# A three-part transformer layer on 8 cores: first macro tile scaled tile by tile, folds moved beside the delta rule, pairs of 1/std and split mixing in the second half

**Profile.** The page is one execution under the profiler, slowest core; times in us unless marked ns, Lnnn a source line. Parts: engine busy times, 40 slices in busy tenths (PEclk is TensorE's granted clock), DMA queues, the critical chain, the costliest instruction groups (busy, mean ns, idle before and its releaser), DMA issues.

```text
span 3514.0 us, 46276 instructions; the slowest of 8 cores (3496.7 to 3514.0 us)
## 1 busy us (share of the span) xinstructions
PE 3215.5 (92%) x16147; PEld 1503.6 (43%) x16466; DVE 2155.5 (61%) x2987; ACT 1295.6 (37%) x1695; POOL 249.6 (7%) x140
## 2 busy tenths in 40 slices
PE   5598988997999999999999987999999999999998
PEld 2243434443544444444444433444444444444443
DVE  4787888853454445444544346666666666666665
ACT  3365565663333333333333113333333333333332
POOL 2316317000000000000000000000000000000000
PEclk9799999998999999999999999999999999999999
DMA  9567768663212111211124732333333333333321
GB/s 203 173 206 210 222 210 230 190 168 112 49 37 61 37 49 37 61 37 49 37 49 84 151 77 45 83 84 83 84 85 84 84 84 84 84 84 84 84 67 59
DMA packets 480739, 351.53 MB, mean 100 GB/s; under 512 B 405376, under 2 KB 405376, under 8 KB 480512
## 3 DMA queue, kind: packets, MB, share of 16 engines
q1 hardware_dynamic: 462496, 306.53, 33.1%
q0 software_dynamic: 16288, 41.95, 5.7%
q10 hardware_dynamic: 1728, 0.08, 0.1%
HBM read 181.78 MB, written 88.08 MB: 77 GB/s over the span
## 4 chain that ended last, share of the span: by engine, by line
PE 66%; DVE 14%; issue 8%; DMA 6%; ACT 5%; SPq 1%; DVEq 0%; ACTq 0%; another core or an unknown queue 0%
PE PX L1439 6%; PE PW L1439 5%; PE PA L1432 4%; PE PTU L1432 4%; PE PB L1432 4%; PE PB L923 3%; PE PA L863 3%; PE PX L775 3%; PE PW L775 3%; DMA ln3T<-lnb 3%; PE PB L863 3%; DVE bnA L1573 3%; PE PA L923 3%; PE PW L287 2%; PE PX L287 2%
## 5 line engine op out<-in xcount | busy, mean ns | idle before, releaser
L287 PE MATMUL PW<-xkT,wk_s 128*128 128x512 bf16 x501 | 125.4, 391 | 53.3 <-DVE xkT L393 26.3
L1173 ACT ACTIVATE S_b<-S_f 128x1024 bf16<-128x1024 f32 x120 | 126.8, 1057 | 120.4 <-DVE S_f L1065 111.6
L1439 PE MATMUL PX<-xkh,wk_s 128*128 128x512 bf16 x508 | 133.7, 409 | 29.5 <-ACT r_sb L1745 29.3
L1439 PE MATMUL PW<-xkh,wk_s 128*128 128x512 bf16 x497 | 129.6, 403 | 33.8 <-ACT r_sb L1745 28.0
L1038 DVE SCALAR_TENSOR_TENSOR nb_Q<-cst,PW 128x512 bf16<-128x512 f32 x96 | 66.0, 687 | 151.9 <-PE PW L828 94.6
L923 PE MATMUL PA<-wt,khat 128*128 128x512 bf16 x482 | 126.7, 379 | 7.0 <-DVE S_f L1065 5.9
L1439 PE MATMUL PW<-bt,w_s 128*128 128x512 bf16 x497 | 121.4, 383 | 11.9 <-DMA bt<-lnb 11.1
L1055 DVE TENSOR_SCALAR wt<-ut,lr_c 128x1024 bf16<-128x1024 bf16 x64 | 31.1, 486 | 163.7 <-ACT ut L1167 163.7
L923 PE MATMUL PB<-wt,khat 128*128 128x512 bf16 x497 | 127.5, 379 | 0.8
L1065 DVE TENSOR_TENSOR S_f<-S_f,PA 128x1024 f32<-128x1024 f32 x56 | 68.1, 1216 | 93.8 <-PE PA L906 93.8
L1158 ACT ACTIVATE nb_MT<-PW 128x512 bf16<-128x512 f32 x96 | 57.2, 595 | 183.2 <-PE PW L839 183.2
(11 more groups left out here) (264 smaller groups left out, 6593.8 us busy)
## 6 DMA issues: line engine op xcount, KB each, us to landing
x0a<-X SPq DMA_DIRECT2D x64, 512.0 KB, 6.0
X1S<-x1b SPq DMA_DIRECT2D x64, 512.0 KB, 3.6
x1i<-X1S SPq DMA_DIRECT2D x64, 512.0 KB, 4.0
OUT<-x1i SPq DMA_DIRECT2D x64, 512.0 KB, 2.7
x0b<-X SPq DMA_DIRECT2D x15, 2048.0 KB, 10.7
A0N<-a0nb SPq DMA_DIRECT2D x64, 256.0 KB, 4.1
xtok<-A0N SPq DMA_DIRECT2D x16, 1024.0 KB, 5.5
pstg<-WG POOLq DMA_DIRECT2D x24, 512.0 KB, 7.1
```

What stands on the lines that cost most here:

```text
L287: i = pe.e.matmul(WX[dk % 2][:, :], wk_s[:, C * ck + 128 * dk:C * ck + 128 * (dk + 1)], XK[m % 2][:, 512 * ck:512 * (ck + 1)], start=(ck = ...
L1173: a.e.activation(out=S_b[:, C * ik:C * (ik + 1)], in_=S_f[:, C * ik:C * (ik + 1)], func=AF.Identity).then_inc(S.c_sb, 1)
L1439: i = pe.e.matmul(bank[:, :], w[:, C * ck + 128 * dk:C * ck + 128 * (dk + 1)], rhs[:, 512 * ck:512 * (ck + 1)], start=(ck == 0), stop=(ck ...
```

**Old kernel.**

| what | value |
|---|---|
| median of 3 runs | 3540.22 us (3525.41 to 3645.16) |
| profiled execution, its own time | 3515.5 us |
| its span, slowest core | 3514.0 us (8 cores: 3496.7 to 3514.0) |
| TensorE (PE) busy | 3215.5 us, 92% |
| VectorE (DVE) busy | 2155.5 us, 61% |
| ScalarE (ACT) busy | 1295.6 us, 37% |
| GpSimd (POOL) busy | 249.6 us, 7% |
| chain that ended last, by engine | PE 66%, DVE 14%, issue 8%, DMA 6%, ACT 5% |

**Task.**

```python
# x: (8, 8192, 1024) f32; C = 1024
def ffn(x, W_r, W_k, W_v, mu_r, mu_k):
    x_prev = concat([zeros(B, 1, C), x[:, :-1]], axis=1)
    xr = mu_r * x + (1 - mu_r) * x_prev
    xk = mu_k * x + (1 - mu_k) * x_prev
    return sigmoid(xr @ W_r.T) * (square(relu(xk @ W_k.T)) @ W_v.T)

def delta(x, ...):                       # layernorm is applied to x before
    q, k, v = split(x @ gates_w + gates_b, 3); lr = x @ lr_w + lr_b
    k = k / norm(k)
    A = tril(k @ k.T, -1) + I
    u = solve_triangular(A, v)
    y = (q @ k.T) @ (lr * u)
    return y @ out_w + out_b

x = x + 0.5 * ffn(layernorm(x), W_r, W_k, W_v, mu_r, mu_k)
a = x + delta(ln(x) * dn_g + dn_b, ...)
a = a + relu((ln(a) * mn_g + mn_b) @ w1 + b1) @ w2 + b2
x = x + a
x = x + 0.5 * ffn(layernorm(x), W_r, W_k, W_v, mu_r, mu_k)
```

**Patch.** In stage A the first macro tile gets 1/std, its bias and its scaling one tile at a time, two PSUM halves take its transposes in turn, k's products wait for one mixed block at a time, and its four r products precede its four v products; its sigmoids are kept in `x1b`. `x1mul` and the mixing of macro tile 1 alternate ahead of the additions and statistics. Loads and ScalarE's work for the first macro tiles are put in another order. Only the first of four folds stays in A; GpSimd does the other three after A's statistics, and stage C sums and adds them at macro tiles 4, 8 and 12. In stage B, `scales2` and `nb_2` work on pairs of tiles, the last two scaled tiles go to the free slot `BT` and not to `lnb2`, `mix_k` is split into halves, the second of which comes between the additions of the next turn, and ScalarE does three relus before `scales1(a, 1)`, and one sigmoid later.

```diff
@@ stage A, TensorE
-                pe.wait_ge(S.a_xk, 8 * (m + 1))
+                if m > 0:
+                    pe.wait_ge(S.a_xk, 8 * (m + 1))
...
                 for ck in range(NCT):
+                    pe.wait_ge(S.a_xk, 8 * m + ck + 1)
...
+                if m == 0:
+                    for j in range(4):
+                        r(0, j)
+                    for j in range(4):
+                        v(0, j)
+                    continue
                 for j in range(4):
                     r(m, j)
                     v(m, j)
-                    for i in range(4):
-                        if j == 1 and FOLD_AT[i] == m:
-                            fold(i, m)
+                    if j == 1 and m == FOLD_AT:
+                        fold(m)
@@ stage A, VectorE
             for j in range(4):
                 bn0(j)
                 ag0(j)
-            nb(0)
-            for j in range(4):
-                cp_ln(0, j)
+                if j >= 1:
+                    nb0(j - 1)
+                if j >= 2:
+                    cp_ln(0, j - 2)
+            nb0(3)
+            cp_ln(0, 2)
+            cp_ln(0, 3)
...
-            x1_tile(0, 0, False)
-            mix(1, range(3))
-            x1_tile(0, 1, False)
-            mix(1, range(3, 6))
-            x1_tile(0, 2, False)
-            mix(1, range(6, 8))
-            x1_tile(0, 3, False)
+            for j in range(4):
+                x1mul(j)
+                mix(1, range(2 * j, 2 * j + 2))
+            for j in range(4):
+                x1add(j)
+                bn1(j)
+                ag1(j)
...
+            nb(3)
+            x1_tile(1, 0, 4 < NM)
+            mix(2, range(4))
+            x1_tile(1, 1, 4 < NM)
+            mix(2, range(4, 8))
+            x1_tile(1, 2, 4 < NM)
+            x1_tile(1, 3, 4 < NM)
@@ stage A, ScalarE
+            a.e.activation(out=lgs[:, 8:9], in_=ccols[:, 0:1], func=AF.Ln)
             for j in range(4):
+                scale0(j)
                 norm0(0, j)
...
                 if m == 0:
+                    sig(0)
+                    sig(1)
                     scales(1)
                     norm0(1, 0)
                     norm0(1, 1)
+                    sig(2)
+                    norm0(1, 2)
+                    sig(3)
+                    norm0(1, 3)
+                elif m == 1:
+                    scales(2)
+                    norm0(2, 0)
+                    norm0(2, 1)
                     sig(0)
...
@@ stage A, SyncE's queue
             load_x(1)
-            load_xa(0)
             for j in range(4):
                 tr_ln(1, j)
-            if NM > 2:
-                load_x(2)
+            load_xa(0)
+            load_xa(1)
+            load_x(2)
...
-                if m == 0 and NM > 2:
+                if m == 0:
+                    load_x(3)
                     for j in range(4):
                         tr_ln(2, j)
@@ GpSimd
+                if n == NCT:
+                    p.wait_ge(S.a_st1, NT)
@@ stage C, TensorE and VectorE
+            def fold(m):
+                pe.wait_ge(S.c_M0, m + 1)
+                pe.wait_ge(S.p_acc, NCT * (FOLD_C[m] + 1))
+                for k in range(NCT):
+                    t = pe.e.matmul(PC[:, 256 + k:257 + k], pacc[:, 128 * k:128 * (k + 1)], one_c[:, :], start=True, stop=True)
+                t.then_inc(S.p_fold, 1)
...
+                v.e.tensor_add(dst[:, :], dst[:, :], PC[:, 256:264]).then_inc(S.p_cols, 1)
@@ stage B, VectorE
                 if a < NM:
                     a1_add(a, 0)
                     bn1(a, 0)
+                if f >= 0:
+                    mix_k(f, range(4, 6))
+                if a < NM:
                     a1_add(a, 1)
                     bn1(a, 1)
+                if f >= 0:
+                    mix_k(f, range(6, 8))
...
-                    for j in range(4):
+                    for j in range(3):
                         x2_add(a, j)
                         bn2(a, j)
-                    nb_2(a)
+                    x2_add(a, 3)
+                    nb_2(a, 0)
+                    bn2(a, 3)
+                    nb_2(a, 1)
                 if f >= 0:
                     t3(f, 1)
                     o_add(f, 1)
+                if a < NM:
+                    mix_k(a, range(4))
+                if f >= 0:
                     t3(f, 2)
                     o_add(f, 2)
-                if a < NM:
-                    mix_k(a, range(8))
@@ stage B, ScalarE
-                    k_relu(f, 0)
+                    for dk in range(3):
+                        k_relu(f, dk)
                 if a < NM:
                     scales1(a, 1)
                 if f >= 0:
-                    k_relu(f, 1)
+                    k_relu(f, 3)
                 if a < NM:
                     norm1(a, 2)
...
-                    scales2(a)
-                if f >= 0 and a == NM:
-                    sig(f, 1)
-                if a < NM:
+                    scales2(a, 0)
                     norm2(a, 0)
                     norm2(a, 1)
-                if f >= 0 and a < NM:
-                    sig(f, 1)
-                if a < NM:
+                    scales2(a, 1)
                     norm2(a, 2)
                     norm2(a, 3)
                 if f >= 0:
+                    sig(f, 1)
                     sig(f, 2)
                     sig(f, 3)
@@ stage B, SyncE's queue
                     x2_tr(a, 1)
                     x2_tr(a, 2)
+                    x2_tr(a, 3)
                 if f >= 0:
                     store(f, 1)
-                if a < NM:
-                    x2_tr(a, 3)
```

More of the change, by code:

```diff
@@ L240, in build @@
         NCST = len(COLN) - len(EARLY)
-        PREP = ([(W["WG"], 0, ck, dnb_c, None, None, 0) for ck in range(NCT)]
-                + [(W["WG"], C, ck, dnb_c, dng_c, WGS, 0) for ck in range(NCT)]
+        PREP = ([(W["WG"], C, ck, dnb_c, dng_c, WGS, 0) for ck in range(NCT)]
+                + [(W["WG"], 0, ck, dnb_c, None, None, 0) for ck in range(NCT)]
                 + [(W["WG"], 2 * C, ck, dnb_c, None, None, 0) for ck in range(NCT)]
                 + [(W["W1"], 0, ck, mnb_c, mng_c, WB["W1"], 0) for ck in range(NCT)])
-        FOLD_AT = [(NM - 4) * (i + 1) // 4 for i in range(4)]
+        FOLD_AT = min(3, NM - 2)
+        FOLD_C = {NM * i // 4: i for i in range(1, 4)}
         def transpose8(pe, dst, src):
@@ L256, in kq, with r_pair, v_pair, r_tile @@
             return t.rearrange("p (k t) -> p k t", t=n)
+        def r_pair(g):
+            return g % 3 if g < 4 else 2 * g % 3
+        def v_pair(g):
+            return (g + 1) % 3 if g < 4 else (2 * g + 1) % 3
+        def r_tile(g):
+            return x1b[:, C * g:C * (g + 1)] if g < 4 else r_sb[:, C * (g % 2):C * (g % 2 + 1)]
         def pe_a(pe):
@@ L281, in k @@
                 n = 8 * m + dk
-                pe.wait_ge(S.a_xk, 8 * (m + 1))
+                if m > 0:
+                    pe.wait_ge(S.a_xk, 8 * (m + 1))
                 pe.wait_ge(S.wk_in, 16)
                 pe.wait_ge(S.a_krelu, n - 1)
-                pe.wait_ge(S.p_cols, sum(1 for x in FOLD_AT if x < m))
+                pe.wait_ge(S.p_cols, int(m > FOLD_AT))
                 for ck in range(NCT):
+                    pe.wait_ge(S.a_xk, 8 * m + ck + 1)
                     i = pe.e.matmul(WX[dk % 2][:, :], wk_s[:, C * ck + 128 * dk:C * ck + 128 * (dk + 1)],
@@ L418, in nb, with evict @@
                 t.then_inc(S.a_nb, 1)
[L420 to L427, removed]
+            def evict():
+                v.wait_ge(S.p_fold, 1)
+                v.wait_ge(S.rank_in, 16)
+                v.e.tensor_add(lrb_bc[:, :], lrb_bc[:, :], PX[:, 8:9])
+                v.e.tensor_add(kb_c[:, :], kb_c[:, :], PX[:, 0:8]).then_inc(S.p_cols, 1)
             def x1mul(g):
@@ L433, in x1mul @@
                 v.wait_ge(S.a_sig, g + 1)
-                v.e.scalar_tensor_tensor(out=x1b[:, C * (g % 4):C * (g % 4 + 1)], in0=ABC[(2 * g + 1) % 3][:, :], scalar=0.5,
-                                         in1=r_sb[:, C * (g % 2):C * (g % 2 + 1)], op0=ALU.mult, op1=ALU.mult
+                v.e.scalar_tensor_tensor(out=x1b[:, C * (g % 4):C * (g % 4 + 1)], in0=ABC[v_pair(g)][:, :], scalar=0.5,
+                                         in1=r_tile(g), op0=ALU.mult, op1=ALU.mult
                                          ).then_inc(S.a_x1m, 1)
@@ L480, in mix0, with nb0 @@
                 v.e.tensor_copy(kq(lnT, LNP)[:, :, LNO - 1], kq(lnT, LNP)[:, :, LNO + 511]).then_inc(S.a_carry, 1)
+            def nb0(j):
+                v.wait_ge(S.a_rs, j + 1)
+                v.e.scalar_tensor_tensor(out=nbs[:, j:j + 1], in0=mv[:, 2 * j:2 * j + 1], scalar=-1.0, in1=rss[:, j:j + 1],
+                                         op0=ALU.mult, op1=ALU.mult).then_inc(S.a_nb, 1)
             for j in range(4):
@@ L518, in dve_a @@
             dve_lr(v)
-            for m in range(1, NM):
+            nb(3)
[5 more added lines that the diff above has]
+            x1_tile(1, 3, 4 < NM)
+            for m in range(2, NM):
```

(84 more changed lines are left out.)

73 lines of the change are left out of this document (41 added, 32 removed).

**Outcome.** Faster: a run takes 3.6% less time than it did.

| | before | after |
|---|---|---|
| median of the runs | 3538.23 us | 3409.11 us |
| ratio, 95% interval | | 0.9637 (0.9576 to 0.9699) |
| profiled execution, slowest core | 3514.0 us | 3397.8 us |
| the other cores, from | 3496.7 us | 3392.3 us |
| TensorE, VectorE, ScalarE, GpSimd busy | 92, 61, 37, 7% | 95, 62, 39, 7% |

The kernel is 3.6% faster. Three lines of the page after: the span, the busy times, and the chain that ended last.

The account below looks back on a forecast made before the run. TensorE was taken to bound the kernel, busy 3215.5 of 3514.0 us, leaving about 300 us idle. Start 25, folds 20 and second half 45 us sum to 90 us off 3535: 3445 us, between 3405 and 3495.

Parts of the forecast that it names:

- the start: First 160 us of stage A: gates ahead of values, tile-by-tile scaling and reordered relus cut TensorE's waits, 25 us net.
- the folds: Stage A: three of four GpSimd bursts move beside the delta rule, 25 us won, 5 us lost there.
- the second half: Stage B, 16 turns of 90.0 us: k products wait less for relus; 3 us a turn, 45 us net.
- the wait that it named in the second half: Stage B: k products wait for relus behind ScalarE's scales, 57.3 us in 30 waits.
- the pairs: Stage B: pairs start scaling before the last sum; no size of its own, within 3 us a turn.
- the split mixing: Stage B: takes work off VectorE's chain ahead of a1; no size of its own, within 3 us a turn.
- 3 us a turn: Stage B: the gain forecast for each of 16 turns after new waits give part back, 45 us net.
- the late norm1: Stage B: new waits for the last tile's later norm1 give part of the gain back; no size of its own.
- the new stall in macro tile 1: Start of stage A: a stall expected from later loads of macro tile 3, included in the 25 us net.
- the late loads: Start of stage A: loads of macro tile 3 go out later and stall macro tile 1; no size of its own.
- idle TensorE in GpSimd's bursts: Stage A: 20 us of idle in 200 us with GpSimd busy 110.33, 1 us where it is busy 7.37.
- The loss beside the delta rule: Delta rule stage: three of four GpSimd bursts moved there were forecast to lose 5 us.

**Why the prediction was right, and which terms were off.**

The forecast was 3445 us, a gain of 90 us (25 by the start, 20 by the folds, 45 by the second half); measured were 3409.11 us, inside the range of 3405 to 3495, and a ratio of 0.9637 (0.9576 to 0.9699). The direction was right, and so was the wait that it named in the second half. The sizes of the parts were not, and that the time lies inside the range, 4 us above its lower end, is partly luck: folds and second half won more than forecast, and the start's miss took part of it back.

**Main cause: the waits behind ScalarE's scales in the second half.** In each of its turns the k products waited twice for a relu that stood in ScalarE's fixed order behind the 1/std of tiles whose statistics VectorE had not finished. On one core these waits fell from 57.3 to 9.0 us and the stage from 1466.9 to 1392.2 us, 75 of the 120 us that this core gained; on another, the stage gave 72 of 100. Two parts of the change carry this, about equally. With the relus' old order put back alone, the stage took 44.0 us more, and one of the two waits returned with 37.3 us. With the new order put alone into the old stage, that wait was gone, the other kept 30.2 us, and the stage took 25 to 43 us less than before. The other part is the pairs of 1/std with their free slot: with everything but the new order, the first relu's wait was 9.5 us, and the stage took 27 to 38 us less than before. As its means the forecast named the pairs and the split mixing, and not the order of the relus.

**The second half's size: predicted 45, measured 72 to 75.** The step that failed took 3 us a turn, the waits alone, for the whole gain. All listed waits of TensorE in the stage fell from 100 to 48 us on one core, 52 us, near the 3 us a turn forecast, with about 6 us of new waits for the late norm1 in it, as foreseen; its stage became 75 us shorter. The other 23 us are matmuls that run faster: TensorE's busy time in the stage fell from 1356.3 to 1333.1 us for the same products. The granted clock was 0.97 of full speed from 2300 to 2600 us before, and 1.00 after; a mean of 0.97 between the two levels of 2.4 and 1.2 GHz is 18 us of those 300 at the lower one. With the wait put back, the eight matmuls after it took 2.86 us instead of 1.89.

**The split mixing: predicted as a gain, measured as none.** It was said to take work off VectorE's chain. With the mixing in one piece again the stage was 6.2 to 7.5 us shorter. VectorE executes the same operations in a turn either way. The pairs of 1/std with their free slot, and the order that goes with them, are what shortened the chain: added to the new relu order, without the split, they took the stage from 1433.7 to 1385.5 us.

**The start: predicted 25 us won, measured 1.3 to 10.2 us lost.** The step that failed is the size of the new stall in macro tile 1, which was expected from the late loads but set below what the new order wins. With the folds alone moved, and the old start, stage A ended at 758.4 us on one core; with the new start at 768.0, 9.6 us later (1.3 to 10.2 on the four cores of its die). In the first 200 us of that core the new start shortens the waits for the first scaling and mix and for the weights of v by 11.5 us, and those for the second mix and its relu by 21 us against the kernel before; but r and v of macro tile 1 now wait 21 us for x1b and a sigmoid, and a wait of 11.2 us for a relu of macro tile 2 is new, for which ScalarE stands 23.5 us behind a store. The mean granted clock there is 0.85, with the old start and moved folds 0.89: 60 against 44 us at the lower level. Ahead of the longest wait for x1b the trace has VectorE waiting for loads of x, 7.9 to 10.2 us on the eight cores, where no core waits for them before or with the folds alone moved: the late loads that were foreseen, at a higher price. How much of the loss they cause is not shown, for no run puts the loads back; the exchange of store and transpose in SyncE's queue moved ScalarE's wait to the next store and saved nothing.

**The folds: predicted 25 won and 5 lost, measured 37.6 won and 10.2 lost on one core** (28 to 38 won on the four cores of its die). Both were right in direction. The reading, idle TensorE in GpSimd's bursts, was right; the cause behind it lies in part with VectorE, four of whose operations with two inputs in SBUF took 526 to 1335 ns on average before and 421 to 1209 after, 32 us in all. GpSimd's arithmetic alone, put back, returned 16 to 20 us; the folds' loads alone, more bunched than they were, returned 22 to 50 us by waits for transposes. Both cost, and how the 37.6 us divide is known only roughly. The loss beside the delta rule is hidden in the changed kernel by a finer wait on VectorE's sums in G, which the prediction did not see: 11.3 us of waits in 14, present before and with the folds alone moved, are gone, and it is the one line in which those two stages differ between the kernel with the folds alone moved (1246.6 us) and the changed kernel (1235.5).

**What to carry to other kernels.**

Where an engine runs a fixed order, look for finished work of the bottleneck that stands behind an instruction that waits for another engine: three relus put ahead of two tiny scales were worth 25 to 45 us, where the rework of the start lost some. Price such a wait with the stretch at the lower clock behind it, not by its length alone. Pulling the first tiles forward gains only if what the following tiles need comes forward too; and work moved to a quieter stage should be priced there as well.

**What the runs showed of the hardware.**

While GpSimd adds two tiles, VectorE's operations on two SBUF inputs hardly advance: in the kernel before, a difference of 0.42 us took 2.56 us beside a GpSimd sum of 2.53 us, and a mix of 0.74 us took 2.82 us beside one of 2.59 us. VectorE's products that read PSUM kept their 1224 ns, and its statistics of one input their 679 to 685 ns. The Trainium skill states such contention, without a size, in "GPSIMD Engine Reference", section "Key points": GpSimd shares its SBUF interfaces with VectorE, with contention for instructions "in a 2-port perf mode or with two SBUF inputs". The trace agrees, with 1335 against 1209 ns on average for the f32 additions beside GpSimd's bursts and without them.

In three bunches put into stage A of the changed kernel, 24 extra loads of 512 KB and 8 stores of 256 KB made VectorE wait 38.0 us for four transposes, the longest 19.0 us, at 0.90 to 0.96 mean busy share of the DMA engines in their stretches.
